# One negative-mask operation for two quads of j tiles, and mask buffers for four quads in place of three

### What does this kernel compute?

```python
Wh = jnp.einsum('nd,hdo->nho', x, W)
s_i = jnp.einsum('nho,ho->nh', Wh, a_src)
s_j = jnp.einsum('nho,ho->nh', Wh, a_dst)
e = jax.nn.leaky_relu(s_i[:, None, :] + s_j[None, :, :], NEG_SLOPE)
mask = (adj_sl != 0)[:, :, None]
e_masked = jnp.where(mask, e, -jnp.inf)
attention = jax.nn.softmax(e_masked, axis=1)
h_prime = jnp.einsum('ijh,jho->iho', attention, Wh)
```

### What was edited?

The buffers `m_pos` and `m_neg` get four slots. `m_neg` is written once for each pair of quads, after `m_pos` of the odd quad, over two slots, and the operation raises `neg_ready` by two. Its view has one more axis.

```diff
-SLOTS = 3
+SLOTS = 4
...
         def words(m):
-            return m.rearrange("p r j i -> p (r j i)").bitcast(U32)
+            return m.rearrange("p k r j i -> p (k r j i)").bitcast(U32)
...
                 last.then_inc(pos_ready, 1)
-                dve.scalar_tensor_tensor(
-                    words(m_neg[:, slot]), words(step[:, g % AHEAD]), net.full[:].bitcast(U32), words(M[:, k]),
-                    ALU.bitwise_xor, ALU.bitwise_and).then_inc(neg_ready, 1)
+                if k % 2:
+                    dve.scalar_tensor_tensor(
+                        words(m_neg[:, slot - 1:slot + 1]), words(step[:, g % AHEAD - 1:g % AHEAD + 1]),
+                        net.full[:].bitcast(U32), words(M[:, k - 1:k + 1]),
+                        ALU.bitwise_xor, ALU.bitwise_and).then_inc(neg_ready, 2)
```

### Where does the old version spend its time?

How to read it: one execution, slowest core, us unless ns; L and a number is a source line. 1 busy time by engine, 2 the same in 40 slices (tenths; PEclk the granted TensorE clock), 3 DMA queues, 4 the chain that set the end, 5 groups by cost and what they waited for, 6 DMA issues and landing times. The chain is left out here.

```text
span 2278.7 us, 45279 instructions
## 1 busy us (share of the span) xinstructions
PE 2182.1 (96%) x17873; PEld 1442.3 (63%) x17873; DVE 1793.9 (79%) x3755; ACT 968.4 (42%) x1074; POOL 355.9 (16%) x116
## 2 busy tenths in 40 slices
PE   8999999999999999999999999798987999999997
PEld 3544456444444444444666666687876999999996
DVE  8888884666666666667676666688887999999998
ACT  5443444000000000003565655112143999999995
POOL 0000000000000000000010100001010577556563
PEclk9999999999999999999999999899998999999999
DMA  9878882000000001002766666222251021220311
GB/s 338 271 235 279 258 266 81 27 10 11 18 10 19 10 9 56 1 0 65 218 208 209 209 208 187 77 85 84 84 176 60 11 86 47 64 88 27 97 39 38
DMA packets 206716, 243.17 MB, mean 107 GB/s; under 512 B 10602, under 2 KB 171692, under 8 KB 206508
## 3 DMA queue, kind: packets, MB, share of 16 engines
q1 hardware_dynamic: 206508, 240.46, 33.9%
HBM read 206.80 MB, written 33.62 MB: 106 GB/s over the span
## 5 line engine op out<-in xcount | busy, mean ns | idle before, releaser
L1111 DVE SCALAR_TENSOR_TENSOR acc<-ps,NN,acc 128x256 f32<-128x256 f32 x992 | 426.5, 479 | 194.2 <-PE ps L1145 166.9
L1976 PE MATMUL ps<-V,m_pos 128*128 128x130 f16 x4096 | 479.0, 218 | 22.6 <-DVE m_neg L1808 22.6
L1231 ACT ACTIVATE step<-s_bc,s_less 128x1024 int8<-128x1024 f32 x452 | 475.6, 1135 | 21.6 <-DVE m_neg L1808 16.4
L1978 PE MATMUL ps<-V,m_neg 128*128 128x130 f16 x4096 | 478.5, 221 | 0.0
L1976 PEld LDWEIGHTS ps<-V,m_pos 128*128 128x128 fp8e5 x4096 | 400.7, 98 | 31.2 <-DVE m_neg L1808 31.1
L1978 PEld LDWEIGHTS ps<-V,m_neg 128*128 128x128 fp8e5 x4096 | 391.3, 96 | 0.0
L1145 PE MATMUL ps<-w2hi,HT_hi 128*128 128x512 f16 x1024 | 388.1, 379 | 0.8 <-PEq L273 0.8
L1145 PE MATMUL ps<-w2lo,HT_hi 128*128 128x512 f16 x1024 | 388.1, 379 | 0.0
L1145 PE MATMUL ps<-w2hi,HT_lo 128*128 128x512 f16 x1024 | 388.1, 379 | 0.0
L1004 PE MATMUL ps<-S,hi 128*128 128x512 f16 x992 | 327.5, 381 | 5.2 <-DVE lo L830 5.2
L1722 POOL TENSOR_SCALAR step<-s_bc,s_less 128x1024 int8<-128x1024 f32 x60 | 295.9, 4932 | 176.5 <-DVE m_neg L1808 176.5
(11 more groups left out here) (223 smaller groups left out, 2502.4 us busy)
## 6 DMA issues: line engine op xcount, KB each, us to landing
raw<-in_adj_t SPq DMA_DIRECT2D x256, 512.0 KB, 4.8
mask<-m SPq DMA_DIRECT2D x64, 256.0 KB, 5.5
raw<-mask SPq DMA_DIRECT2D x128, 128.0 KB, 2.1
M<-mask SPq DMA_DIRECT2D x32, 512.0 KB, 5.0
w2raw<-in_w SPq DMA_DIRECT2D x32, 256.0 KB, 3.0
xr<-x SPq DMA_DIRECT2D x32, 256.0 KB, 5.2
x<-xn SPq DMA_DIRECT2D x32, 256.0 KB, 4.5
s_bc<-s_rows SPq DMA_DIRECT2D x16, 512.0 KB, 4.4
```

The source lines that it names most:

```text
L1111: dve.scalar_tensor_tensor(acc[:, n], ps[:, n % 8, k * D:(k + 1) * D], weight, acc[:, n], ALU.mult, ALU.add).then_inc(chain, 1)
L1231: return act.activation(net.step[:, g % AHEAD, :, j], net.s_bc[:, h % 2].rearrange("p (r i) -> p r i", i=RB), ACT.Sign, bias=net.s_less[:, ...
L1976: pe.matmul(ps[:, t, 0:W2], m_pos[:, slot, t // 2, j, part].bitcast(F8), V[:, jt, h, 0].rearrange("p q f -> p (q f)"), start=go, stop=stop)
L1978: return pe.matmul(ps[:, t, W2:2 * W2], m_neg[:, slot, t // 2, j, part].bitcast(F8), V[:, jt, h, 1].rearrange("p q f -> p (q f)"), start=F ...
```

### How fast was the old version?

| | before |
|---|---|
| time, median of 3 | 2280.72 us (2278.03 to 2281.81) |
| the profiled execution's own time | 2280.44 us |
| its span | 2278.7 us |
| PE busy | 2182.1 us, 96% |
| DVE busy | 1793.9 us, 79% |
| ACT busy | 968.4 us, 42% |
| POOL busy | 355.9 us, 16% |
| the stretch 1900 to 2000 us, inside the attention | PE 96.76 us, DVE 99.49, ACT 96.19, POOL 59.92 |

### What did the forecast say?

VectorE was taken to set the attention's pace; a serial loop at 14 head boundaries (+51 us), first pair (3.6) and last head (3) gave +58, 2338 us; 4 for the clock made 2342 us, 80% range 2315 to 2366.

### Faster or slower?

The kernel now needs 3.7% more time.

| | before | after |
|---|---|---|
| time, median of 4 | 2280.88 us | 2365.51 us (2364.32 to 2367.45) |
| ratio | | 1.0374, 95% interval 1.0356 to 1.0392 |
| the profiled execution's own time | 2280.44 us | 2365.79 us |
| its span | 2278.7 us | 2364.0 us |
| PE busy | 2182.1 us, 96% | 2208.4 us, 93% |

The changed kernel is 3.7% slower, by 85 us. Start with the waits of the attention, 1760 to 2364 us: engine and line, whom it waited for, then us in total, times, and the longest.

A forecast was written before the change was run, and what follows sets the result against it.

The forecast's parts named there:

- the way: Whole kernel: the change makes it slower, 2342 us; chances slower 0.93, same 0.03, faster 0.04.
- the loop: Head boundary: TensorE's quads, readout, m_pos of quad 1 and merged m_neg run serially, 34.5 us a head against 30.8, +51 us.
- What bounds the kernel: Attention: VectorE sets the pace at 30.8 us a head, almost never idle; TensorE's own work is about 29.4 us.
- start and end: Attention's ends: later start of the first pair adds about 3.6 us, the last head's pair released together 3 us.
- The failed step: the clock: TensorE after 4.7 us idle at each boundary: slower clock, up to 20 us if every time; 4 us put in.
- The saved instructions: VectorE: 64 of 128 m_neg instructions removed at 0.14 us fixed cost each, saving 9 us at most.
- The other side: Head boundary: TensorE holds enough ready quads, only saved fixed costs count, near 2273 us; faster given 0.04.
- The four slots: Buffers m_pos and m_neg: the fourth slot keeps slot reuse off the boundary path; no size given.

### Why the prediction had the way and the loop right, and where its size failed

The change merges the negative-mask operation of two quads, and the prediction said that this would be slower, 2342 us with 2315 to 2366 as range. Measured were 2365.5 us, and 1.0374 times before: 85 us more where 61 were forecast, and the median at the very top of the range.

The main cause is the serial loop at the boundary of two heads. TensorE may start quad 0 of a head only after the merged mask of quads 0 and 1; VectorE makes that one after the readout of the last head's accumulators; and the readout waits for TensorE's last quad. With the readout moved behind the merged masks, and every pair still merged, the kernel took 2289.7 us: 76 of the 85 us are gone. With only the pair of quads 0 and 1 merged it took 2365.7 us: the whole loss. The prediction laid the loss to that pair, and this is not all of it: with that pair single and the other three merged, the kernel still took 2357.2 us, 77 us more than before. There the last pair reaches TensorE late, the readout waits for it, and the masks behind the readout are late in turn. So making only some of the masks single, in either of these two ways, leaves the loop closed.

Point by point:

- **What bounds the kernel.** The prediction said that VectorE sets the pace of the attention at 30.8 us a head, and that TensorE needs 29.4 us. Right, though 30.8 us was one head, and the mean of 14 is 31.1; that leaves TensorE 1.7 us of slack a head, less than the 3 us by which a merged mask releases the even quad later.
- **The loop.** It was put at 34.5 us a head: TensorE's eight quads 29.4, readout of the last part 0.8, positive masks of quad 1 1.6, merged negative mask 2.3, waits 0.4; with start and end +58 us, 2338 us. With 72 matmuls added in TensorE's idle time, so that its clock stayed at 1.00, a head took 34.9 us and the kernel 2339.0 us: the sum was right to 1 us, but in part by luck, as the errors of its parts cancel. By that kernel's timeline against the one before, the first readout came 0.4 us later where the prediction had 3.6 for the start, the 14 heads between took 52.9 us more (51), and from the last regular readout to the end it was 4.4 us more (3): 57.7 us. The 51 again hold two errors that nearly cancel, 34.5 for 34.9 us a head and 30.8 for 31.1.
- **The failed step: the clock.** The prediction said that an idle spell at each boundary might bring TensorE's clock down, "up to 20 us" if every time, and put in 4. It happened every time: at all 15 boundaries TensorE resumed at 0.50 after 4.83 us of idle time, and the mean clock from 1850 to 2150 us fell from 1.00 to 0.92. The added matmuls, which kept the clock up, made the kernel 26.6 us faster, and that is the size of the term, 1.8 us a boundary. It was mis-sized by 23 us, nearly the whole error of the prediction (23.5). The row it rested on (clock 0.58 in the 4 us after an idle spell of 3 us) already showed the dip, and there was no row for it to happen only one time in five. Even "up to 20" was low: 0.42 of 4 us is 1.7 us a time, 24 over the 14 boundaries that the prediction counted. TensorE's own loss was larger still, by an estimate at least 32 us, from the clock over the first 5 us of work after each of the 15 idle times; that the difference was hidden in waits for VectorE is likely and not shown.
- **The Trainium skill on idle gaps.** The Trainium skill, TensorE: Matmul & The Clock Gate, section The HAM clock gate, says that "the default state is throttled, and activity releases the throttle", and the table of its section Why this matters for your kernels warns against idle gaps of TensorE in the middle of a kernel. The trace agrees: a gap of 3.8 us and one of 4.8 us were each followed by a clock of 0.50.
- **The saved instructions.** A merged mask holds VectorE 2.26 us (2038.28 to 2040.54 in the timeline of the kernel with the later readout) against 2 x 1.2, so about 0.13 us are saved for each pair, 8 us in all, where the prediction had 9 at most. None of it was seen in the time: with the later readout, merged and single masks took 2289.7 and 2290.6 us, which the runs don't tell apart; in the 11 regular heads of both it was 31.0 against 31.2 us, about half of the 0.5 us a head that the instructions would give. The Trainium skill, VectorE: DVE Perf Modes, section The TRN2 errata, says that operations that read SBUF pay a fixed extra latency per instruction; the trace agrees in kind, with these 0.13 us.
- **The other side.** The prediction gave 2273 us for the case that TensorE keeps enough ready quads across the boundary. The later readout comes near that case, with TensorE waiting 1.2 to 1.9 us for masks once a head and at full clock, and the kernel still took 2289.7 us: in three heads the masks of quad 1 wait 3.6 us for GpSimd's part of the scores' signs, which the readout had covered before. So no run shows a gain in time from merging.
- **The four slots.** Alone they took 2279.1 us against 2278.9: nothing. The prediction gave them no term.

Not settled: how much of the remaining 9 us of the later readout is GpSimd's late step and how much the first and last head. By the timelines the three slow heads took 99.06 - 92.31 = 6.75 us more than in the kernel before, the first readout came 4.0 us later, the other 11 heads took 1.9 us less, and the end 0.7 us more; a run that takes GpSimd's wait away was not tried. Nor did a run tell which of the three later pairs costs the 77 us.

### What carries over to other kernels?

Merging two producer operations saves one fixed cost and delays the first half of the result by the whole of the second half's preparation. Compare that delay (3 us here) with the consumer's slack over the period (1.7 us here), and look for a place where the producer itself waits for the consumer: there the delay closes a loop and is paid in every period. Here it cost 87 us with only the first pair merged and 77 with only the other three. Where such a loop leaves TensorE idle for some microseconds, price the half clock that follows at every repetition, not at some of them: it was 27 of 85 us here.

### What did the runs show of the hardware?

- At each of the 15 boundaries of the changed kernel, 4.83 us of idle time were followed by a TensorE clock of 0.50 over the first 2.5 us of work, and of 0.50 to 0.73 over the first 5; at the boundary shown it came back to 1.00 after about 4.6 us of work. Idle times of 3.8 to 3.9 us, with only the later pairs merged, were followed by 0.50 to 0.67 over 5 us. In the kernel before, an idle time of 3.05 us ahead of the attention was followed by 0.58 over 4 us. Idle times of 1.2 to 1.9 us, with the later readout, left the clock at 1.00. Matmuls whose result nothing reads, put in the idle time, held it at 1.00 and made the kernel faster by 26.6 us.
- One and the same GpSimd operation (128x1024, f32 to int8) took 4.3 us as a median and 10.4 us at most, in the kernel with the later readout; the longest came in the first block of rows, and operations that took about twice the median (8.8 us) came in later blocks too. In the kernel before, the longest took 11.7 us. The spans on that engine are rough, but VectorE waited 3.6 us for it three times.
